# Two stages of a fused kernel joined in another order: linear attention and soft slots

### What does this kernel compute?

```python
# layer 1, attention (linear)
q, k, v = split(h @ Wqkv + bqkv);  q, k = centred;  q2 = q*q;  k2 = k*k
q2 = l2norm(q2 / (q2.sum(2) + 1e-7), axis=-1)      # over channels
k2 = l2norm(k2 / (k2.sum(2) + 1e-7), axis=-2)      # over tokens
kv = einsum("bnc,bnd->bcd", k2, v)
x  = x + ga * ((v + einsum("bnc,bcd->bnd", q2, kv) / sqrt(N)) @ Wln + bln)
# layer 1, feed-forward (slots)
h = layernorm(x) * (1 + cb) + sb
xn, se = rms_norm(h, gamma_x), rms_norm(slot_embeds, gamma_slot)
logits = einsum("bsd,etd->bset", xn, se)           # 256 tokens x 512 slots per batch
dispatch = softmax(logits, axis=1)                 # over tokens
slots = einsum("bsd,bset->betd", xn, dispatch)
processed = gelu(slots @ w1) @ w2
combine = softmax(logits.reshape(b, s, e*t), -1)   # over slots
x = x + gb * einsum("bnd,bsn->bsd", processed, combine)
```

### What was edited?

The modulation of the first slots batch moves from the last step of the linear attention to the end of the step before; it now works in place in the slots' own `ht` instead of through the shared `h0`. Its squares, sums and norms move ahead with it, and its tokens are scaled right after the last rescaled values. Its transposes stand between the two groups of the last states' products. The low part of the tokens comes ahead of the last key norms, the second batch's modulation ahead of the last state weights, and GpSimd's reciprocal deviation for that batch ahead of its last key norms. Both groups of logits are now issued ahead of the last read-out, and the slot maxima ahead of its query sums. In the first full window (b = 1) the transposes of batch 1 follow the dispatch products instead of preceding them. In every step the offsets of the step after next now close VectorE's list, behind the shift by the bias.

```diff
@@ -1331,10 +1331,11 @@
                 norm_pool_rstd(nc, pool, s, "n", NT, T, N, q + 2)
             elif q + 2 == STEPS:
                 L.slots.pool_rstd(pool)
+            if q + 1 == STEPS:
+                L.slots.pool_norms(pool, 0)
             pool_queries(pool, q - 1)
-        L.slots.pool_norms(pool, 0)
+        L.slots.pool_next_rstd(pool)
         pool_kernel(pool, STEPS - 1)
-        L.slots.pool_next_rstd(pool)
         pool_queries(pool, STEPS - 1)
 
 
@@ -1428,6 +1429,9 @@
             if q >= 2:
                 vector_output(dve, q - 2)
             vector_kernel(dve, q - 1)
+            if q + 1 == STEPS:
+                L.slots.vector_sums(dve, 0)
+            vector_scaled(dve, q)
             if q + 2 <= STEPS:
                 dve.wait_ge(s["n_h0"], NT * (q + 1))
             if q + 2 < STEPS:
@@ -1435,26 +1439,23 @@
             elif q + 2 == STEPS:
                 L.slots.vector_stats(dve, 0)
             else:
-                dve.wait_ge(s["ht_ps"], STEPS)
-                L.slots.vector_modulated(dve, 0)
+                L.slots.vector_norms(dve, 0)
+                L.slots.vector_tokens(dve, 0)
                 L.slots.vector_stats(dve, 1)
-            vector_scaled(dve, q)
+            vector_query_sums(dve, q - 1)
+            vector_shifted(dve, q)
             if q + 2 < STEPS:
                 vector_offsets(dve, q + 2)
-            if q + 1 == STEPS:
-                L.slots.vector_sums(dve, 0)
-            vector_query_sums(dve, q - 1)
-            vector_shifted(dve, q)
+            elif q + 2 == STEPS:
+                L.slots.vector_modulated(dve, 0)
+        L.slots.vector_low(dve, 0)
         vector_kernel_norm(dve, STEPS - 1)
-        L.slots.vector_norms(dve, 0)
-        L.slots.vector_tokens(dve, 0)
+        L.slots.vector_modulated(dve, 1)
         vector_kernel(dve, STEPS - 1)
-        L.slots.vector_low(dve, 0)
         vector_output(dve, STEPS - 2)
-        L.slots.vector_modulated(dve, 1)
         L.slots.vector_token_maxima(dve, 0)
+        L.slots.vector_slot_maxima(dve, 0)
         vector_query_sums(dve, STEPS - 1)
-        L.slots.vector_slot_maxima(dve, 0)
         vector_output(dve, STEPS - 1)
 
 
@@ -1500,11 +1501,11 @@
         for q in range(1, STEPS):
             if q + 1 < STEPS:
                 scalar_apply(act, q + 1)
+            else:
+                L.slots.scalar_squares(act, 0)
             scalar_keys(act, q)
             if q + 1 < STEPS:
                 scalar_front(act, q + 1)
-            else:
-                L.slots.scalar_squares(act, 0)
             scalar_queries(act, q)
         L.slots.scalar_high(act, 0)
 
@@ -1548,12 +1549,14 @@
                                     start=False, stop=False, skip_group_check=True)
         last.then_inc(s["ka"], 1)
 
-    def tensor_states(pe, q):
+    def tensor_shift(pe, q):
         pe.wait_ge(s["ar"], q + 1)
         for t in range(NT):
             b = SB * q + t // TB
             last = nc.tensor.matmul(ka_ps[:, t, D:2 * D], pick[:, b, :], bias[:, 2, :], start=False, stop=True, skip_group_check=True)
         last.then_inc(s["bln"], 1)
+
+    def tensor_states(pe, q):
         pe.wait_ge(s["rk2"], q + 1)
         pe.wait_ge(s["k4"], q + 1)
         need(pe, s["kw"], SB * q)
@@ -1563,6 +1566,8 @@
             for t in range(TB):
                 nc.tensor.matmul(kv_ps[:, SB * D + k:SB * D + k + 1], k4[:, TB * k + t, :], rk2[:, TB * k + t:TB * k + t + 1],
                                  start=(t == 0), stop=(t == TB - 1))
+        if q + 1 == STEPS:
+            L.slots.tensor_tokens(pe, 0)
         for k in range(SB):
             for t in range(TB):
                 last = nc.tensor.matmul(kv_ps[:, k * D:(k + 1) * D], k2[:, TB * k + t, :], ar[:, TB * k + t, :],
@@ -1583,6 +1588,7 @@
 
     def tensor(pe):
         tensor_transposed(pe, 1)
+        tensor_shift(pe, 0)
         tensor_states(pe, 0)
         for q in range(1, STEPS):
             tensor_queries(pe, q)
@@ -1590,12 +1596,12 @@
             tensor_read(pe, q - 1)
             if q + 1 < STEPS:
                 tensor_transposed(pe, q + 1)
+            tensor_shift(pe, q)
             tensor_states(pe, q)
-        L.slots.tensor_tokens(pe, 0)
         L.slots.tensor_token_logits(pe, 0, 0)
         L.slots.tensor_token_logits(pe, 0, 1)
+        L.slots.tensor_slot_logits(pe, 0)
         tensor_read(pe, STEPS - 1)
-        L.slots.tensor_slot_logits(pe, 0)
 
     L.sync, L.pool_weights, L.pool = sync, pool_weights, pool
     L.vector_weights, L.vector_stats, L.vector_apply, L.vector_scaled, L.vector = vector_weights, vector_stats, vector_apply, vector_scaled, vector
@@ -1714,10 +1720,10 @@
             dve.wait_ge(s["n_rstd"], b)
             dve.wait_ge(s["hsq"], b)
         for t, x in enumerate(tiles(b)):
-            nc.vector.scalar_tensor_tensor(h0[:, t, :], x, N["mv"][:, t, 0:1], row("scr", b), ALU.subtract, ALU.mult).then_inc(s["h1"], 1)
+            nc.vector.scalar_tensor_tensor(ht[:, t, :], x, N["mv"][:, t, 0:1], row("scr", b), ALU.subtract, ALU.mult).then_inc(s["h1"], 1)
         dve.wait_ge(s["h1"], TB * (b + 1))
         for t in range(TB):
-            nc.vector.scalar_tensor_tensor(ht[:, t, :], h0[:, t, :], N["rstd"][:, t:t + 1], row("shr", b), ALU.mult, ALU.add).then_inc(s["ht"], 1)
+            nc.vector.scalar_tensor_tensor(ht[:, t, :], ht[:, t, :], N["rstd"][:, t:t + 1], row("shr", b), ALU.mult, ALU.add).then_inc(s["ht"], 1)
 
     def vector_sums(dve, b):
         dve.wait_ge(s["hsq"], b + 1)
@@ -1888,7 +1894,7 @@
                         last = nc.tensor.matmul(mb[:, k * P:(k + 1) * P], hid[:, j, k * P:(k + 1) * P], T["w2"][:, j, :],
                                                 start=(j == 0), stop=(j == HC - 1))
                 last.then_inc(s["pr_ps"], 1)
-            if fresh:
+            if fresh and tail:
                 tensor_tokens(pe, b, par)
             if back:
                 pe.wait_ge(s["disp"], b)
@@ -1901,6 +1907,8 @@
                         last = nc.tensor.matmul(slot_out(k, D + 1), disp[:, t, k * P:(k + 1) * P], xns[1 - par][:, t, :],
                                                 start=(t == 0), stop=(t == TB - 1), skip_group_check=True)
                 last.then_inc(s["sl_ps"], 1)
+            if fresh and not tail:
+                tensor_tokens(pe, b, par)
             if tail:
                 pe.wait_ge(s["comb"], b - 1)
                 pe.wait_ge(s["proc"], b - 1)
```

### What does the profiler show before the change?

The page is one execution under the profiler, slowest core; times in us unless marked ns, Lnnn a source line. Parts: engine busy times, 40 slices in busy tenths (PEclk is TensorE's granted clock), DMA queues, the critical chain, the costliest instruction groups (busy, mean ns, idle before and its releaser), DMA issues. The chain is left out here.

```text
span 558.2 us, 8773 instructions
## 1 busy us (share of the span) xinstructions
PE 494.9 (89%) x2965; PEld 390.4 (70%) x2965; DVE 401.4 (72%) x1062; ACT 307.7 (55%) x511; POOL 167.5 (30%) x182
## 2 busy tenths in 40 slices
PE   4698999999897779978999999998976999999984
PEld 4465666666664558766877878877865888888873
DVE  6878789888886676767788696667865677777621
ACT  2686577777775435635654745455421555555540
POOL 5212222221211535425455455663221111111000
PEclk9999899999999589979999999999957999999989
DMA  3533122222400210000000000000000000000020
GB/s 102 159 94 102 36 80 81 72 72 70 158 2 2 53 48 1 1 0 0 2 1 1 1 1 1 2 1 1 1 1 0 1 2 0 0 1 2 1 67 9
DMA packets 14509, 17.10 MB, mean 31 GB/s; under 512 B 2506, under 2 KB 12420, under 8 KB 14468
## 3 DMA queue, kind: packets, MB, share of 16 engines
q1 hardware_dynamic: 14084, 16.26, 9.4%
q10 hardware_dynamic: 384, 0.33, 0.2%
HBM read 9.22 MB, written 1.07 MB: 18 GB/s over the span
## 5 line engine op out<-in xcount | busy, mean ns | idle before, releaser
L945 POOL TENSOR_TENSOR aw_lo<-aw,aw_hi 128x512 fp32r<-128x512 f32 x68 | 88.2, 1303 | 70.6 <-ACT aw_hi L1111 70.4
L500 DVE TENSOR_REDUCE a_mx<-a_ring 128x2 f32<-128x512 f32 x128 | 85.4, 685 | 23.8 <-PE a_ring L711 23.2
L591 ACT ACTIVATE a_pt<-a_st 128x512 f32<-128x512 f32 x128 | 74.2, 596 | 31.6 <-PE a_st L737 30.0
L1028 DVE TENSOR_TENSOR su<-sg,t_c 128x512 f32<-128x512 f32 x68 | 46.5, 684 | 37.5 <-PE t_c L1179 23.2
L1106 ACT ACTIVATE sg<-t_b 128x512 f32<-128x512 f32 x68 | 40.3, 593 | 53.0 <-PE t_b L1179 52.9
L711 PE MATMUL a_ring<-a_kblk,a_qs 96*128 96x512 f32 x128 | 64.1, 507 | 5.5 <-DMA a_kblk<-a_qk_lo 2.4
L737 PE MATMUL a_st<-a_qs,a_kblk 128*128 128x256 f32 x256 | 55.4, 301 | 4.5 <-ACT a_qs L583 2.4
L737 PEld LDWEIGHTS a_st<-a_qs,a_kblk 128*128 128x128 f32 x256 | 47.5, 197 | 16.1 <-ACT a_pt L591 7.1
L1111 ACT ACTIVATE aw_hi<-aw 128x512 fp32r<-128x512 f32 x68 | 42.4, 627 | 26.5 <-DVE aw L1037 25.7
L1037 DVE TENSOR_TENSOR aw<-su,t_a 128x512 f32<-128x512 f32 x64 | 44.0, 689 | 8.2 <-POOL aw_lo L945 1.6
L711 PEld LDWEIGHTS a_ring<-a_kblk,a_qs 96*128 96x128 f32 x128 | 26.0, 205 | 26.4 <-DVE a_mx L500 16.4
(11 more groups left out here) (295 smaller groups left out, 1148.3 us busy)
## 6 DMA issues: line engine op xcount, KB each, us to landing
a_qs<-a_qk_hi SPq DMA_DIRECT2D x16, 128.0 KB
a_kblk<-a_qk_hi SPq DMA_DIRECT2D x60, 32.0 KB
a_raw<-in_gu_dram SPq DMA_DIRECT2D x2, 576.0 KB, 3.8
a_qs<-a_qk_lo SPq DMA_DIRECT2D x8, 128.0 KB
a_wmod<-in_gu_dram SPq DMA_DIRECT2D x2, 512.0 KB, 4.2
a_kblk<-a_qk_lo SPq DMA_DIRECT2D x30, 32.0 KB
out_dram<-x SPq DMA_DIRECT2D x1, 896.0 KB, 5.5
x<-in_L_attn_q_dram SPq DMA_DIRECT2D x1, 768.0 KB, 4.4
```

The source lines that it names most:

```text
L500: nc.vector.tensor_reduce(mx[:, qt, g, 2 * ip:2 * ip + 2], ring[k % 2][:, :, :], AX.X, ALU.max).then_inc(s["max"], 1)
L591: nc.scalar.activation(pt[:, g % 2, nt, 2 * ip:2 * ip + 2, :], st[k % 2][:, :, :], ACT.Exp, scale=ATTN_SCALE).then_inc(s["pt"], 1)
L945: nc.gpsimd.tensor_tensor(aw_lo[:, n % HL, :], aw[:, n % AW, :], aw_hi[:, n % HL, :].bitcast(F32), ALU.subtract).then_inc(s["aw_lo"], 1)
L1028: nc.vector.tensor_tensor(su[:, n % SU, :], sg[:, n % 2, :], u_ps[n % 2][:, :], ALU.mult).then_inc(s["su"], 1)
```

### How long did it take before?

| | before |
|---|---|
| time, median of 3 runs (lowest to highest) | 557.08 us (555.01 to 558.2) |
| the profiled execution: its own time, its span | 560.01 us, 558.2 us |
| busy: TensorE matmul, VectorE, ScalarE, GpSimd | 494.9, 401.4, 307.7, 167.5 us |
| mean granted TensorE clock | 0.953 |

### What did the forecast say?

Waits, not the work of one engine, were taken to bound the stretch from 402 to 432 us. Order gain, work given back and clock summed as -6.3 + 1.2 - 0.5 = -5.6 us, giving 551.5 us, range 547.5 to 554.8.

### Faster or slower?

New time over old: 0.9946, so faster.

| | before | after |
|---|---|---|
| median of 18 runs (lowest to highest) | 558.73 us (554.46 to 561.34) | 555.83 us (552.54 to 557.15) |
| span of the profiled execution | 558.2 us | 554.9 us |
| mean granted TensorE clock in it | 0.953 | 0.956 |

The ratio is 0.9946, 95% interval 0.9925 to 0.9967: faster by about 3.0 us, where 5.6 us had been forecast. The forecast of 551.5 us started from the three runs known then, whose median was 557.08 us; over 18 runs the kernel before has 558.73 us.

What follows compares the result with a forecast made beforehand.

Steps and rivals of the forecast that it cites:

- The clock takes half a microsecond either way: Between 402 and 432 us: granted clock, 0.62 before, falls again at remaining waits over 1 us; counted as -0.5 us.
- Earlier last states: First batch's modulation no longer precedes the last key sums, so the last states begin about 0.9 us earlier.
- Logits at 409 us, maxima subtracted at 418 us, dispatch at 421.5 us: Logits at 409 instead of 412.81 us, maxima end near 417.7, dispatch products at 421.5 instead of 427.85: 6.3 us gained.
- Given back by order, 1.2 us: Second batch's transposes come behind the dispatch products and VectorE takes remainders before slot sums: about 1.2 us lost.
- The forecast's way to the other side: New waits hold the clock low well beyond 434 us, ten microseconds of matmul taking twenty: about 561 us; slower 0.05.

### Why was the prediction wrong?

**Main cause.** The change was forecast to save 5.6 us and saved 3.0. The places in time up to the dispatch products came out almost as forecast; what the forecast had mis-sized is TensorE's clock. In what follows the hand-over is the stretch from the last step's bias product to the first hidden-layer product. In the changed kernel the granted clock was 0.50 (half) from 417 to 430 us, and from the first dispatch product to the first hidden-layer product it took 10.36 us, against 7.00 us before. With the otherwise idle TensorE time in the hand-over filled with products that nobody reads, the clock stayed at 1.00, that stretch took 7.20 us, and the kernel took 550.93 us, 0.9856 of the kernel before. Filler behind the logits alone gave 7.19 us and 551.66 us.

**"The clock takes half a microsecond either way": the step that failed.** The forecast expected the clock to fall again, priced that at half a microsecond either way, and counted it in its sum as 0.5 us gained. Behind the start of the dispatch products the half clock cost 1.17 us before (7.00 us unfilled, 5.83 us filled) and 3.16 us after (10.36 and 7.20 us): 2.0 us more. With +2.0 in place of the -0.5 the forecast's sum becomes -6.3 + 1.2 + 2.0 = -3.1 us, close to the 3.0 us measured.

**The time itself.** It came out at 555.83 us, 4.3 us over the forecast of 551.5. Of these, 2.7 us are the smaller saving; the other 1.65 us are the starting point, a median of three runs (557.08 us) where 18 runs gave 558.73 us.

**Earlier last states: right.** They were forecast 0.9 us earlier. The wait ahead of the last step's bias product fell from 1.56 to 0.38 us; measured from the bias product one step earlier it came 0.86 us earlier (8.08 against 8.94 us), and from the first step's, 0.6 us earlier (24.78 against 25.38 us), since the modulation now lies in the step before.

**Logits at 409 us, maxima subtracted at 418 us, dispatch at 421.5 us: right in time, by luck in part.** They came at 409.11, 417.61 and 421.42 us. But the forecast put the 6.3 us gained there down to order alone. In the kernel before, the stretch from the last bias product to the dispatch took 22.05 us unfilled and 17.41 us filled: 4.64 us of it were half clock. In the changed kernel it took 15.90 and 15.75 us. So 4.5 of the 6.15 us gained up to the dispatch products were half clock that the work on the path no longer paid for, and 1.66 us were order.

**Given back by order, 1.2 us: right.** With the clock held, the stretch from the dispatch products to the hidden layer took 7.20 us in the new order and 5.83 us in the old, 1.37 us more. With the second batch's transposes put back ahead of the dispatch products, the hand-over took 26.14 instead of 26.26 us and the kernel 556.64 us: the transposes behind the dispatch products go, but a wait of 3.92 us for the second batch's tokens stands ahead of them.

**What the change is worth without the clock.** Filled, the hand-over takes 23.24 us in the old order and 22.95 in the new. Unfilled, half clock on it cost 5.8 us before and 3.3 us after. So of the 2.8 us by which the change shortens the hand-over, 2.5 us are less half clock on the path. The filled kernels took 552.93 and 550.93 us in all, but the intervals against the kernel before overlap, so those 2.0 us are not resolved; of the 3.2 us between their profiled spans, 1.3 us lie behind the first hidden-layer product, where the filled old order had a stretch of half clock near 535 us (0.58 from 534 to 537 us) and the filled new order had 1.00. These splits rest on one trace of each kernel.

All timed runs together bear on it too. A straight line through the times and mean granted clocks of 26 runs of the kernel before and 18 of the changed kernel puts the changed kernel 2.1 us (standard error 0.3) below the other at the same mean clock; the average of the mean clocks was 0.956 before and 0.959 after. So most of the saving is not more full clock over the whole kernel. Whether it is order, or half clock that falls where it costs less, this fit can't tell. Over the ten runs of the changed kernel with the slot logits put back behind the read-out, the time lay between 551.89 and 559.9 us, and the mean clock between 0.977 and 0.956; when the clock comes back is partly a matter of the run.

**The forecast's way to the other side** (the new waits hold the clock low well beyond 434 us, 561 us in all) did not happen: the clock was back between 430 and 431 us in both kernels.

### What carries over to other kernels?

Where TensorE alternates between short work and waits of one to two microseconds, read the granted clock stretch by stretch and price the path at both levels, once for the order before and once for the new one; an earlier start is not a gain if the work that starts there then runs at half clock. To learn what a rearrangement is worth by itself, compare both orders with the idle time filled, and check that the filler is done before the work behind it could start. The filler may be worth more than the rearrangement: here it brought the order before to 0.988 of its time, where the rearrangement alone brought it to 0.995. Before forecasting a time, time the starting kernel often enough: here the median of three runs lay 1.65 us below that of 18.

### What did the runs show of the hardware?

The clock was expected to fall behind waits of over 1 us, and did: in the changed kernel TensorE was idle 1.53 us ahead of the last read-out and 1.41 us ahead of the subtraction of the maxima, and the clock was at 0.50 from 417 us on. Not expected was that it fell near 407 us, with a wait of only 0.38 us ahead, in a stretch of one-column and 128-column products with a weight load each:

```profile
404.00 1.14 PE L1586 MATMUL t_c<-l_kw,l_q 128*128 128x129 f32 x8
...
406.02 1.17 PE L1567 MATMUL t_y<-l_rk,l_k 128*128 128x1 f32 x8
...
407.50 1.92 PE L1573 MATMUL t_y<-l_ar,l_k 128*128 128x128 f32 x8
```

The eight products of L1573 took 1.92 us there. The same line took 1.14 us a step earlier, at 398.78 us. Neither the wait nor the products explain this fall by themselves: in the kernels with the transposes first and with the slot logits last, which have the same list up to there and waits of 0.38 and 0.40 us, the clock stayed at 1.00 through these products (409.39 and 403.60 us), which took 1.06 us.

With 52 filler products of 256 columns in the waits of the new order and 67 in those of the old, the clock stayed at 1.00 from 404 to 430 us. Filling didn't hold it always: with the slot logits behind the read-out it fell at 412 us, filled (after a wait of 1.01 us) as well as unfilled (3.38 us). The Trainium skill, "TensorE: Matmul & The Clock Gate", section "HAM oscillation — how this bites in real kernels", describes a kernel in which waits for DMA of about 3 to 5 us between bursts of products throttle the clock again, so that each burst starts slow. The traces of the two orders agree in kind, 0.50 with the waits left idle and 1.00 with them filled, but not in length: in the changed kernel no wait ahead of the fall at 417 us was over 1.53 us.

The weight loads slow down with the products. The sixteen dispatch products of 128x129, each with its own load, took 3.78 us at 0.50 in the changed kernel and 1.96 us at 1.00 in the filled kernel before; the median load took 333 and 192 ns, the median product 422 and 275 ns.
